# Masked attention of 64 jobs and rotated attention of 16 jobs: two staged pipelines, or one of 80 jobs

### Which function is being tuned?

```python
# L2_ffn: four experts, each a 16-head attention over the tokens that chose it
for e in range(4):
    q, k, v = xn @ wq[e] + bq[e], xn @ wk[e] + bk[e], xn @ wv[e] + bv[e]
    att = softmax(where(valid, einsum('bqhd,bkhd->bhqk', q, k) * 0.5, -1e9))
    x += gate[e] * ((att @ v) @ wo[e] + bo[e])
# L3_attn: layer norm of that x, one 16-head attention with rotary q and k
xn = layernorm(x)
q, k = rotary(xn @ wq + bq), rotary(xn @ wk + bk)
x += (softmax(q @ k.T * scale) @ v) @ wo + bo
```

### What does the change do?

The second entry of the stage is gone; the 16 rotated jobs become jobs 64 to 79 of the same pipeline. A job is called late when it is one of these. The layer norm between the two is done inside steps: its statistics in step 58 (for the first 28 tiles) and step 67 (for the last 4), one small operation to a slot, with a square root on ScalarE in each; its scaling and its transposes for job s+5 in steps 59 to 74, through the same single shared bank, as one more use (`n`) at the end of the step. Late jobs read the normalised tokens in place, without GpSimd's copy. The mask row of a late job is overwritten by a copy of the zero row in each step. The loop has 13 rounds instead of 14, so steps 56 to 81 are written out. Three buffers of the router now lie in the tile of the probabilities.

```diff
+STATS_AT = (4 * 14 + 2, 4 * 16 + 3)
+LATE_TILES = (slice(0, 28), slice(28, 32))
+    def late(self, off):
+        return self.turns is None and self.at + off >= self.plan.early
...
-    jobs, unroll, first = BATCHES * weights, 4, 4
-    plan = Plan(jobs, weights, unroll, first, rounds=(jobs - LEAD - first) // unroll, drain=2)
+    early, unroll, first = BATCHES * weights, 4, 4
+    jobs = early + (BATCHES if then else 0)
+    plan = Plan(jobs, weights, unroll, first, rounds=(early - (2 if then else 1) * LEAD - first) // unroll, drain=2, early=early)
-    plan.misc_uses = [("qk", 3)] + ([("qk2", 3)] if rotary else []) + [("o", -2), ("m", 0), ("y", -2), ("out", -2), ("v", 0)]
+    plan.misc_uses = [("qk", 3), ("qk2", 3), ("o", -2), ("m", 0), ("y", -2), ("out", -2), ("v", 0), ("n", 5)]
...
-                if masked:
+                if then and s.late(2):
+                    sp.dma_start(stackk[MASK_ROW:P:GROUP_ROWS, b, :, :], stackk[ZERO_ROW:P:GROUP_ROWS, b, :, :]).then_inc(stack_ready, 16)
+                elif masked:
...
             def project_qk(s, kind, wq, wk):
-                pe.wait_ge(tokens_ready, s.n(3, 1, 1))
+                if s.late(3) and then:
+                    wait_taken(pe, s, "n", 3)
+                    xc = m.xT16[:, s.batch(3), :]
+                else:
+                    pe.wait_ge(tokens_ready, s.n(3, 1, 1))
+                    xc = xcur[:, s.quarter(3), :]
...
+            def turn_late(s):
+                b = s.batch(5)
+                pe.wait_ge(late_xn, b + 1)
+                ps, full = fill(s, "n", 5)
+                for t in range(2):
+                    mm = pe.transpose(ps[:, t * P:(t + 1) * P], norm.xn[:, b % 2, t, :], m.identity[:, :])
+                mm.then_inc(full, 1)
...
-                    if u == 3 and s.has(3) and rotary:
-                        project_qk(s, "qk2", w.wq2, w.wk2)
+                    if u == 3 and s.has(3) and then and s.late(3):
+                        project_qk(s, "qk2", then.wq2, then.wk2)
...
+                if then and s.has(5) and s.late(5):
+                    turn_late(s)
...
+            def late_roots(c):
+                tiles = LATE_TILES[c]
+                act.wait_ge(late_step, 12 * c + 7)
+                act.activation(norm.small[:, 3, tiles], norm.small[:, 6, tiles], ACT.Sqrt).then_inc(late_root, 1)
...
                     exponential(s, u)
+                    if u == 7 and then and s.at in STATS_AT:
+                        late_roots(STATS_AT.index(s.at))
...
+                if then and s.has(5) and s.late(5):
+                    ps, taken = wait_full(act, s, "n", 5)
+                    act.activation(m.xT16[:, s.batch(5), :], ps[:, 0:SEQ], ACT.Copy).then_inc(taken, 1)
...
+            def late_statistics(c, k):
...
+            def late_normalise(s):
+                b = s.batch(5)
+                dve.wait_ge(late_step, 12 if b < BATCHES - 2 else 24)
+                if b >= 2:
+                    bank, count = s.use("n", 3)
+                    dve.wait_ge(misc_full[bank], count)
+                for t in range(2):
+                    n = 2 * b + t
+                    last = dve.tensor_scalar(norm.xn[:, b % 2, t, :], m.x32[:, b, t, :], norm.small[:, 0, n:n + 1], norm.small[:, 4, n:n + 1],
+                                             ALU.subtract, ALU.mult)
+                last.then_inc(late_xn, 1)
...
                     if s.has(1):
                         maxima(s, u)
+                    if then and s.at in STATS_AT:
+                        late_statistics(STATS_AT.index(s.at), u)
+                    if u == 12 and then and s.has(5) and s.late(5):
+                        late_normalise(s)
...
-        attention8(nc, m, "a2", m.l2, weights=EXPERTS, masked=True)
-        attention8(nc, m, "a3", m.l3, rotary=True, clear_mask=True)
+        attention8(nc, m, "a2", m.l2, weights=EXPERTS, masked=True, then=m.l3)
```

More of the change, by code:

```diff
@@ L48, with __init__, uses @@
 NEG = -1e30
+LATE_KINDS = ("qk2", "n")
 class Plan:
-    def __init__(self, jobs, weights, unroll, first, rounds, drain, misc_uses=(), misc_banks=2):
+    def __init__(self, jobs, weights, unroll, first, rounds, drain, misc_uses=(), misc_banks=2, early=None):
         self.jobs, self.weights, self.unroll, self.first = jobs, weights, unroll, first
         self.rounds, self.drain, self.misc_uses, self.misc_banks = rounds, drain, misc_uses, misc_banks
+        self.early = jobs if early is None else early
+    def uses(self, kind, job):
+        return 0 <= job < self.jobs and (kind not in LATE_KINDS or job >= self.early)
 class Weights:
@@ L347, in quarter @@
         return (self.at + off) % 4
+    def late(self, off):
+        return self.turns is None and self.at + off >= self.plan.early
     def expert(self, off):
-        return (self.at + off) % self.plan.weights
+        return 0 if self.late(off) else (self.at + off) % self.plan.weights
     def batch(self, off):
+        if self.late(off) and self.plan.early < self.plan.jobs:
+            return self.at + off - self.plan.early
         b = (self.at + off) // self.plan.weights
@@ L361, in use @@
         step = self.at + off - uses[mine][1]
-        n = sum(0 <= at + o < self.plan.jobs for at in range(-LEAD, step) for _, o in uses)
-        n += sum(0 <= step + o < self.plan.jobs for _, o in uses[:mine + 1])
+        n = sum(self.plan.uses(k, at + o) for at in range(-LEAD, step) for k, o in uses)
+        n += sum(self.plan.uses(k, step + o) for k, o in uses[:mine + 1])
         banks = self.plan.misc_banks
-        past = self.turns * (self.plan.unroll * len(uses) // banks) if self.turns is not None else 0
+        past = self.turns * (self.plan.unroll * sum(k not in LATE_KINDS for k, _ in uses) // banks) if self.turns is not None else 0
         return (n - 1) % banks, past + (n - 1) // banks + 1
@@ L397, in ring, with attention8 @@
     return [(of[k], next(d for d in range(1, slots) if of[k - d] == of[k])) for k in range(slots)]
-def attention8(nc, m, name, w, weights=1, rotary=False, masked=False, clear_mask=False):
-    jobs, unroll, first = BATCHES * weights, 4, 4
-    plan = Plan(jobs, weights, unroll, first, rounds=(jobs - LEAD - first) // unroll, drain=2)
+def attention8(nc, m, name, w, weights=1, masked=False, then=None):
+    early, unroll, first = BATCHES * weights, 4, 4
+    jobs = early + (BATCHES if then else 0)
+    plan = Plan(jobs, weights, unroll, first, rounds=(early - (2 if then else 1) * LEAD - first) // unroll, drain=2, early=early)
     plan.misc_banks = MISC_BANKS
-    plan.misc_uses = [("qk", 3)] + ([("qk2", 3)] if rotary else []) + [("o", -2), ("m", 0), ("y", -2), ("out", -2), ("v", 0)]
+    plan.misc_uses = [("qk", 3), ("qk2", 3), ("o", -2), ("m", 0), ("y", -2), ("out", -2), ("v", 0), ("n", 5)]
     with ExitStack() as ctx:
@@ L414, in attention8 @@
         xcur = sb("xcur", [P, 4, SEQ])
-        projections = 2 if rotary else 1
+        projections = 2 if then else 1
         raw = sb("raw", [P, projections, 2, SEQ])
-        turned = sb("turned", [P, 2, SEQ]) if rotary else None
+        turned = sb("turned", [P, 2, SEQ]) if then else None
         rest = sb("rest", [P, 2, SEQ])
@@ L435, in attention8 @@
         norm = Norm(m, sem, sb, psT[0:2])
-        route = Router(m, w, sem, sb, norm, psS[0:2], psS[2], probs[0:EXPERTS, 0:TILES // 4, :].rearrange("e g n -> e (g n)")) if masked else None
+        route = Router(m, w, sem, sb, norm, psS[0:2], psS[2], probs) if masked else None
         scratch = nc.dram_tensor(f"{name}_scratch", (2, 2, 6, P, SEQ), BF16, kind="Internal").ap()
         stats_done = sem("stats_done")
-        ones_set, mask_cleared, tokens_ready = sem("ones_set"), sem("mask_cleared"), sem("tokens_ready")
+        ones_set, tokens_ready = sem("ones_set"), sem("tokens_ready")
+        late_step, late_root, late_xn = sem("late_step"), sem("late_root"), sem("late_xn")
         sp_passed, pool_passed = sem("sp_passed"), sem("pool_passed")
@@ L455, in attention8, with of @@
         heads_of = lambda k: values[:, k, :, VALUE_AT:].rearrange("p t (h c) -> p t h c", c=SLOT)
+        def of(s, off):
+            return then if s.late(off) else w
         def place(h):
@@ L492, in _ @@
         def _(sp):
-            if clear_mask:
-                for r in (0, GROUP_ROWS):
-                    sp.dma_start(stackk[r + MASK_ROW:r + MASK_ROW + 1, :, :, :], stackk[r + ZERO_ROW:r + ZERO_ROW + 1, :, :, :]).then_inc(mask_cleared, 16)
             def max_rows(s):
@@ L563, in project_v @@
                 ps, full = fill(s, "v", 0)
+                x = m.xT16[:, s.batch(0), :] if then and s.late(0) else xcur[:, s.quarter(0), :]
                 for t in range(2):
-                    mm = pe.matmul(ps[:, t * D:(t + 1) * D], xcur[:, s.quarter(0), t * P:(t + 1) * P],
-                                   w.wv[:, s.expert(0), :], start=True, stop=True)
+                    mm = pe.matmul(ps[:, t * D:(t + 1) * D], x[:, t * P:(t + 1) * P],
```

(78 more changed lines are left out.)

5 lines of the change are left out of this document (1 added, 4 removed).

### What does the profiler show before the change?

The page is one execution under the profiler, slowest core; times in us unless marked ns, Lnnn a source line. Parts: engine busy times, 40 slices in busy tenths (PEclk is TensorE's granted clock), DMA queues, the critical chain, the costliest instruction groups (busy, mean ns, idle before and its releaser), DMA issues. The chain is left out here.

```text
span 2394.1 us, 67544 instructions
## 1 busy us (share of the span) xinstructions
PE 2124.7 (89%) x21559; PEld 1258.6 (53%) x21573; DVE 1812.2 (76%) x4546; ACT 1459.1 (61%) x3719; POOL 700.9 (29%) x1237
## 2 busy tenths in 40 slices
PE   5999999986999895757999999999999968999798
PEld 4776777754445463442445555555555534444355
DVE  7878877745889446765889999999899846777564
ACT  3555656532688623322878888888888835778431
POOL 2111111102333001222433444433444235662110
PEclk9999999997899897766999999999999967999899
DMA  5000000001443000003334433444443213331000
GB/s 160 2 2 2 2 2 2 2 1 51 130 129 120 2 1 1 1 0 95 126 122 130 131 127 127 131 129 129 132 131 124 81 44 106 109 111 62 1 15 21
DMA packets 198383, 167.17 MB, mean 70 GB/s; under 512 B 15445, under 2 KB 178230, under 8 KB 198198
## 3 DMA queue, kind: packets, MB, share of 16 engines
q1 hardware_dynamic: 198198, 164.81, 21.7%
HBM read 85.42 MB, written 77.63 MB: 68 GB/s over the span
## 5 line engine op out<-in xcount | busy, mean ns | idle before, releaser
L787 DVE TENSOR_REDUCE a_rowmax<-a_psS 128x2 f32<-128x512 f32 x1536 | 963.2, 684 | 148.5 <-PE a_psS L572 144.0
L721 ACT ACTIVATE a_probs<-a_psT 128x512 f32<-128x512 f32 x1536 | 827.7, 600 | 229.4 <-PE a_psT L579 229.1
L572 PE MATMUL a_psS<-stackk,stackq 49*128 49x256 bf16 x3072 | 506.7, 282 | 48.9 <-DMA stackq<-a_negmaxT 18.0
L579 PE MATMUL a_psT<-stackq,stackk 51*128 51x256 bf16 x3072 | 482.4, 275 | 3.2 <-ACT a_probs L721 2.9
L623 PE MATMUL a_psO<-a_probs,values 128*32 128x256 f32 x6144 | 413.7, 387 | 2.1 <-ACT a_probs L721 2.1
L572 PEld LDWEIGHTS a_psS<-stackk,stackq 49*128 49x128 bf16 x3072 | 221.5, 96 | 307.6 <-DVE a_rowmax L787 118.9
L623 PEld LDWEIGHTS a_psO<-a_probs,values 128*32 128x32 f32 x6144 | 160.9, 109 | 146.5 <-issue 55.6
L1075 ACT ACTIVATE a_probs<-a_psS,a_negmax 128x256 f32<-128x256 f32 x256 | 121.3, 474 | 182.6 <-DVE a_negmax L1099 182.6
L579 PEld LDWEIGHTS a_psT<-stackq,stackk 51*128 51x128 bf16 x3072 | 216.7, 95 | 24.8 <-ACT a_probs L721 12.1
L959 POOL TENSOR_TENSOR a_vr<-a_v,a_rsum 128x256 f32<-128x256 f32 x128 | 80.0, 625 | 391.7 <-DVE a_rsum L1160 371.4
L853 POOL COPY a_xcur<-xT 128x256 f32 (+1 forms) x96 | 38.2, 398 | 520.1 <-ACT values L739 394.4
(11 more groups left out here) (281 smaller groups left out, 3918.7 us busy)
## 6 DMA issues: line engine op xcount, KB each, us to landing
a_scratch<-a_parts SPq DMA_DIRECT2D x192, 192.0 KB, 2.3
stackq<-a_scratch SPq DMA_DIRECT2D x192, 192.0 KB
stackk<-a_scratch SPq DMA_DIRECT2D x192, 192.0 KB
a_scratch<-a_parts SPq DMA_DIRECT2D x192, 128.0 KB, 2.3
a_scratch<-a_parts SPq DMA_DIRECT2D x192, 64.0 KB, 1.9
stackq<-a_negmaxT SPq DMA_DIRECT2D x192, 8.0 KB
x<-in_x SPq DMA_DIRECT2D x4, 512.0 KB, 6.0
out<-x SPq DMA_DIRECT2D x8, 256.0 KB, 2.3
```

What stands on the lines that cost most here:

```text
L572: return pe.matmul(psS[score_bank(s, u)[0]][:, t * SEQ:(t + 1) * SEQ], stackq[r:r + MAX_ROW, b, pr, t * P:(t + 1) * P], stackk[r:r + MAX_R ...
L579: return pe.matmul(psT[shifted_bank(s, u)[0]][:, t * SEQ:(t + 1) * SEQ], stackk[r:r + ZERO_ROW, b, pr, t * P:(t + 1) * P], stackq[r:r + ZE ...
L721: act.activation(probs[:, h, :], psT[shifted_bank(s, u)[0]][:, :], ACT.Exp, scale=w.exp_scale).then_inc(exp_done, 1)
L787: dve.tensor_reduce(rowmax[:, s.parity(1), u, :], psS[score_bank(s, u)[0]][:, :].rearrange("p (t k) -> p t k", t=2), AX_X, ALU.max).then_i ...
```

### How long did it take before?

| what | value |
|---|---|
| median of 3 runs | 2396.68 us (2392.45 to 2397.12) |
| the profiled execution's own time | 2395.96 us |
| its span | 2394.1 us |
| busy: PE, VectorE (DVE), ScalarE (ACT), GpSimd (POOL) | 89%, 76%, 61%, 29% |
| granted clock, 1600 to 1930 us | 1.00 |
| granted clock, 1930 to 1940 us | 0.72 |
| granted clock, 1940 to 1980 us | 0.50 |
| granted clock, 1980 to 2080 us | 0.87 |
| granted clock, 2080 to 2180 us | 1.00 |

### What did the forecast say?

It took PE to bound the masked steps; 65 us off the boundary, less 5 for projections, 16 for the tokens' turn and 6 for statistics, saves 38 us, giving 2358 us, between 2347 and 2371 us.

### Faster or slower?

Change in run time: -1.6%.

The changed kernel takes 2358.46 us (median of 4 runs, 2355.11 to 2367.23) against 2395.61 us for the kernel before (2392.45 to 2397.12, the same runs as ahead of the change and one more). The ratio is 0.9842 with a 95% interval of 0.9823 to 0.9861, so it is faster by 1.4 to 1.8%, or 37 us. The profiled execution took 2357.85 us, its span is 2356.1 us.

A forecast was written before the change was run, and what follows sets the result against it.

The forecast's parts named there:

- PE bounds the masked steps: Masked steps: PE is the bound, 58.98 of 60 us busy at full clock, at 12.2 us a step.
- merging takes 65 us from the boundary: Last masked maximum to first rotated output: 113.2 us become three rotated steps and about 4.2 us, 48 us; 65 us go.
- the tokens' turn: End of 16 steps: two transposes of 0.29 us and a ScalarE copy through the single bank, 1 us each, 16 us.
- the rotated projections of the first two jobs: Steps 61 and 62: the rotated projections of jobs 64 and 65 fall there, at 2.4 us each, so 5 us back.
- two steps with statistics and a square root: Two steps: twelve small statistics operations and a square root amid the exponentials in each, 3 us each, 6 us.
- Its sum: Whole kernel: 65 - 5 - 16 - 6 = 38 us saved.
- code loading and the copy of the mask row: Written-out steps and mask row: no cost, as steps 60 to 62 kept pace and the copy replaces an equal-sized DMA.
- strongest way to a slower kernel: End of 16 steps: PE waits for ScalarE, 4 us instead of 1, 48 us more, 2406 us; chance of slower 0.03.

### Why was the prediction right?

The prediction was 2358 us; 2358.46 us were measured. The main cause of the gain is that the second pipeline's drain and fill are gone. In the kernel before, 91.7 us passed between the last masked output and the first rotated one, in the changed kernel 15.3 us. The stretch from the output of job 60 to that of job 64, the first rotated one, shrank from 123.1 to 61.4 us. Without the norm in either kernel, one pipeline is still 49.6 us faster than two (2347.16 against 2396.72 us), so it is the pipeline's ends that pay and not the hiding of the norm. With the norm the difference is 37 us.

Why a fill is so long: the first job's way to its first maxima is a chain through ScalarE, GpSimd and memory. With the norm left out of the kernel before, GpSimd started at once, its round for the first job took 13.5 us, the way through memory to PE's first scores another 13.2 us, and the first maxima came 27.7 us after the masked stage, where they had come after 34.3 us. That kernel took 2396.72 us against 2398.68, a ratio of 0.9988 (0.9971 to 1.0006): the norm was nearly free where it stood, with at most 7 us by that interval. Leaving the rotation of the first two jobs out of GpSimd's work brought the first maxima 3.5 us forward.

Point by point, as the prediction had it:

- It said that PE bounds the masked steps, at 12.2 us each. They are 12.2 us after the change as well, and work added to them lengthened them. For the statistics and the square root, which are not PE's work, this went by a wait: PE stood 1.32 us for an exponential in that step. So PE's bound was close enough to the other engines that their additions were not free either.
- It said that merging takes 65 us from the boundary, when the tokens' turn is not counted. From job 60 to job 64 the changed kernel with its norm left out has 58.2 us where the kernel before has 123.1: 64.9 us. But 3.2 us of this, in the reading and in the prediction alike, is a stop of PE in the trace of the kernel before (at 2010.82 us) that waits for nothing the trace shows. Drain, norm and fill themselves cost about 62 us.
- It said 5 us for the rotated projections of the first two jobs, now in masked steps, with 2.4 us each. In the kernel with the norm left out these four steps took 5.7 us more than before.
- It said 1 us for the tokens' turn in each of 16 steps, 16 us together, a guess from the transposes and the one shared bank. The steps are 15.3 us with the norm and 14.4 without, so 0.9 us and 14 us: 0.44 us of transposes and 0.39 us in which PE waits for ScalarE's copy.
- It said 3 us for each of two steps with statistics and a square root, 6 us. The two steps were 2.1 and 2.4 us longer than their neighbours, and without the statistics and roots they were 1.9 and 2.3 us shorter. By the whole kernel's time (2358.31 us without them) nothing can be told apart at this size.
- Its sum was 38 us. With the measured terms it is 65 - 6 - 14 - 4.5 = 40.5 us, and the trace has 41.6 us less from job 56 to job 79. The span fell by 38.0 us, since the stretches that the change leaves alone came out 3.6 us longer, which is within what executions differ by. So part of the exact hit is luck: the saving held 3.2 us of a stop that merging does not explain, the costs were rated 2.5 us too high (27 us against 24.5), and the rest of the kernel came out 3.6 us longer.
- It gave code loading and the copy of the mask row, which each rotated job now needs, nothing. Nothing in the comparison needs them; neither was tried by itself.
- Its strongest way to a slower kernel, 4 us lost at the end of each of 16 steps, did not happen: ScalarE empties the bank 0.39 us after PE wants it.

The boundary ran at half clock (granted 0.50 from 1940 to 1980 us), and it is natural to put the gain down to that. With idle matmuls in PE's waits the clock stood at 1.00 from 1940 to 1970 us, and the distance from the last masked to the first rotated output fell from 91.7 to 84.7 us only, 3.2 us of which is the stop of PE, and the kernel's time not at all (2400.98 against 2398.74 us, ratio 1.0013, 0.9999 to 1.0027). The half clock was a small part of the cost, 3.8 us in this trace, and mostly its sign. In that kernel the clock still fell in the first full steps, so the share of these steps stays a bound, an estimate: at full clock three rotated steps and the way to the reciprocal would take about 48 us, where 53.6 us were measured from the first maxima, or 50.4 without the stop, so 2.4 us. The Trainium skill, "TensorE: Matmul & The Clock Gate", "What's actually happening", gives PE's clock two states, 1.2 GHz when idle and 2.4 GHz when busy. The rows agree on the two levels: in the kernel before the granted clock was 1.00 to the end of the drain, fell to 0.50 while PE stood still for 5.5 us behind the barrier, and was 1.00 in the steady steps from 2080 us on. But it stayed at 0.50 from 1970 to 1990 us, where the profile has PE busy 9.41 and 8.86 of each 10 us.

What stays open: four changes made the boundary of the two-pipeline kernel shorter. From the last masked to the first rotated output they took off 10.5 us (no norm), 4.8 and 7.0 us (idle matmuls for the clock) and 6.6 us (no rotation for two jobs), each time with the 3.2 us of the stop in it, and the kernel's time changed by 3 us at most. Jobs 64 to 79 took 205 to 210 us in those traces against 203.0. In three of the four traces some of it is stops of PE of 2.5 to 3.5 us that the trace gives to nothing; for the rest, and for the stops themselves, no cause was found.

### What carries over to other kernels?

When two stages run the same software pipeline one after the other, price the boundary as the time from an output ahead of the drain to the first output of the other, less the steps that one pipeline would take for the same outputs; here it was 123.1 - 58.2 = 65 us, some 3 us of it a stop of PE, with jobs of 12 to 15 us and a pipeline six steps deep. Look for what the fill waits for one after the other: making a part of the boundary cheaper (the norm, the clock, a few operations) gave nothing that could be measured, taking the boundary away gave nearly all of it. Work moved into the steps of a bound engine is paid for, so its price is the engine's own time and its wait, times the steps: 0.9 us times 16 here and 4.5 us for the statistics, for a norm whose removal gained 2 us where it stood, no more than the measurement is uncertain. And look through the stretch that you price for stops that no wait explains: one of 3.2 us lay in this one.

### What did the runs show of the hardware?

- A switch of ScalarE's table is one load of 1.28 us, and the function starts 0.01 us behind it; two switches with a root of 0.23 us between them held the exponentials up by 2.85 us.
- PE stops now and then for 2 to 3.5 us with nothing released (the trace says "issue"), at other places in each trace. Five of the eight traces have such a stop of 2 us or more between 1150 and 2200 us, the kernel before among them (3.2 us). There the granted clock was 1.00 from 2000 to 2009 us, ahead of the stop, and 0.50 from 2010 to 2016 us, right behind it.
- With idle matmuls of 128x512 in PE's waits, from 1935.9 us on, the granted clock was 1.00 from 1940 to 1970 us, where it was 0.50 without them. It fell in the first full step behind them (0.67 from 1970 to 1980 us, 0.50 from 1980), where PE's scores waited for VectorE's maxima and PE was busy 6.17 of 10 us.
